# Last batch divided in two parts from the division on, value constants loaded instead of set, and a new order of steps

**Profile.** How to read it: one execution, slowest core, us unless ns; L and a number is a source line. 1 busy time by engine, 2 the same in 40 slices (tenths; PEclk the granted TensorE clock), 3 DMA queues, 4 the chain that set the end, 5 groups by cost and what they waited for, 6 DMA issues and landing times.

```text
span 253.2 us, 3501 instructions
## 1 busy us (share of the span) xinstructions
PE 216.0 (85%) x1219; PEld 107.4 (42%) x1219; DVE 160.0 (63%) x420; ACT 108.3 (43%) x200; POOL 35.9 (14%) x96
## 2 busy tenths in 40 slices
PE   7756956977977999898999999979978789979893
PEld 2424722433931335574434547623333424344441
DVE  2777934298752358986677878567498443256561
ACT  2358203731037488415756564274043283710100
POOL 5505750200050020005000000310000010001000
PEclk9999988997798899999999999999999986999998
DMA  6980503930023500120063010203501210000002
GB/s 179 303 215 4 113 6 124 184 61 0 0 54 127 124 1 1 41 54 0 17 176 58 0 43 1 57 0 132 117 0 39 65 37 0 3 0 3 0 0 83
DMA packets 21959, 15.32 MB, mean 61 GB/s; under 512 B 10501, under 2 KB 21085, under 8 KB 21853
## 3 DMA queue, kind: packets, MB, share of 16 engines
q1 hardware_dynamic: 21940, 15.10, 23.5%
HBM read 9.72 MB, written 5.37 MB: 60 GB/s over the span
## 4 chain that ended last, share of the span: by engine, by line
PE 55%; DVE 26%; ACT 6%; POOL 5%; issue 5%; DMA 1%; POOLq 0%; SPq 0%; DVEq 0%; ACTq 0%
DVE nm L753 10%; PE bank L1066 9%; PE bank L853 7%; PE bank L1001 5%; PE bank L981 5%; PE bank L951 5%; PE bank L910 4%; PE bank L848 4%; PE bank L997 3%; PE bank L891 3%; DVE y L645 3%; DVE st L635 2%; PE bank L1056 2%; POOL rs L439 2%; ACT w L531 2%
## 5 line engine op out<-in xcount | busy, mean ns | idle before, releaser
L753 DVE TENSOR_REDUCE nm<-bank 128x3 f32<-128x462 f32 x88 | 49.6, 619 | 11.7 <-PE bank L951 11.1
L591 ACT ACTIVATE pt<-bank 128x512 f32<-128x512 f32 x64 | 34.8, 596 | 17.8 <-PE bank L981 17.6
L951 PE MATMUL bank<-kA,qs 128*128 128x308 bf16 (+1 forms) x172 | 30.1, 270 | 6.8 <-DVE nm L753 5.9
L827 DVE TENSOR_TENSOR ym<-bank,y3T 128x512 f32<-128x512 f32 x32 | 20.8, 685 | 19.9 <-PE bank L1056 19.9
L848 PE MATMUL bank<-idle 128*128 128x512 bf16 x111 | 30.0, 407 | 3.3 <-DVE idle L630 1.5
L1066 PE MATMUL bank<-ym,ewT 128*128 128x512 f32 x64 | 30.8, 595 | 0.0
L951 PEld LDWEIGHTS bank<-kA,qs 128*128 128x128 bf16 x172 | 12.4, 98 | 29.7 <-DVE nm L753 25.0
L437 POOL TENSOR_SCALAR ve<-mv 128x4 f32<-128x4 f32 x12 | 2.3, 195 | 151.5 <-DVE mv L638 151.1
L981 PE MATMUL bank<-qs,kB 128*128 128x512 bf16 x64 | 21.8, 411 | 1.7 <-ACT ptail L591 0.9
L891 PE MATMUL bank<-y1Tg,y1T 128*128 128x512 f32 x32 | 17.8, 639 | 6.0 <-ACT w L531 6.0
L531 ACT ACTIVATE w<-bank,snsq,sgn 128x512 f32<-128x512 f32 x16 | 12.2, 776 | 15.6 <-DVE rm L662 15.6
(11 more groups left out here) (134 smaller groups left out, 273.0 us busy)
## 6 DMA issues: line engine op xcount, KB each, us to landing
qs<-q_scratch SPq DMA_DIRECT2D x8, 384.0 KB, 4.9
q_scratch<-qpart SPq DMA_DIRECT2D x4, 384.0 KB, 2.4
xs<-in_x_dram SPq DMA_DIRECT2D x4, 256.0 KB, 7.4
q_scratch<-qpart SPq DMA_DIRECT2D x4, 256.0 KB, 2.1
out_dram<-ob SPq DMA_DIRECT2D x4, 256.0 KB, 2.3
kA<-k_scratch SPq DMA_DIRECT2D x8, 120.0 KB, 2.8
kB<-k_scratch SPq DMA_DIRECT2D x8, 120.0 KB, 2.5
kA<-in_k_aug_dram SPq DMA_DIRECT2D x1, 640.0 KB, 6.7
```

The costliest lines, as they stand in the source:

```text
L591: nc.scalar.activation(dst, ST[n % 2][:, :], ACT.Exp).then_inc(exps, 1)
L753: v.tensor_reduce(negated[:, GROUP * g:GROUP * g + heads], MX[n % 2][:, 0:heads * J].rearrange("p (s j) -> p s j", s=heads), AX.X, ALU.max ...
L827: v.tensor_tensor(ym[:, e, :], MX[n % 2][:, :], y3T[:, :], ALU.mult).then_inc(mx_free, 1)
L951: last = mm(MX[n % 2][:, at * J:(at + heads) * J], qs[:, b % 2, a, tile(t)], kA[:, s:s + heads, a, 0:J], start=True, stop=True)
```

**Old kernel.**

| | before |
|---|---|
| time, median of 3 | 253.85 us |
| the profiled execution: time, span | 255.22 us, 253.2 us |
| busy: TensorE, VectorE, ScalarE, GpSimd | 216.0, 160.0, 108.3, 35.9 us |
| share of the chain that ended last: TensorE, VectorE, ScalarE, GpSimd | 55%, 26%, 6%, 5% |
| granted TensorE clock, mean | 0.956 |
| granted clock 36 to 48 us, 60 to 70, 200 to 210, 210 to 220 | 0.86, 0.66, 0.84, 0.82 |
| warming matmuls (line 848) | 111, busy 30.0 us |

**Task.**

```python
def attn(x, gamma):
    sq = jnp.sum(x * x, axis=-1)
    dist_sq = sq[:, :, None] + sq[:, None, :] - 2.0 * jnp.einsum('bie,bje->bij', x, x)
    return softmax(-gamma * jnp.maximum(dist_sq, 0.0)) @ x
def xattn(query, key, value, ...):
    q, k, v = heads(query @ Wq.T + bq), heads(key @ Wk.T + bk), heads(value @ Wv.T + bv)
    scores = q @ k.T / sqrt(8) + slopes * (i - j)
    return merge(softmax(scores) @ v) @ Wo.T + bo
def ffn(h, router_w, router_b, expert_w, expert_b):
    mask = one_hot(top_k(softmax(h @ router_w.T + router_b), 2)).sum(axis=-2)
    return einsum('bse,ehd,bsd->bsh', mask, expert_w, h) + einsum('bse,eh->bsh', mask, expert_b)
x = x + attn(_layernorm(x), gamma)
x = x + xattn(_layernorm(x), ctx, ctx, ...)
x = x + ffn(_layernorm(x), ...)
```

**Patch.** From the division on, the last batch is worked in two parts of 256 tokens, each with a bank of its own (A0, A1; for the output projection ST[0], ST[1]); the other batches stay whole. The constant parts of the value weights vm and vt (zeros and ones), which VectorE set, are loaded by DMA from two new inputs, 8 KB and 4 KB a partition in SBUF and 1.5 MB in all, behind x and ahead of the expert weights; VectorE adds the values and their biases later in its order. The lists of all engines are ordered anew, and WARM holds 91 warming matmuls instead of 111. In the cut diff the lists are shown at the head and, for TensorE, at the end.

```diff
     "gpsimd": """
-        rstd1:0 rstd1:1 weights:0 rstd2:0 rstd1:2 rstd2:1 rstd1:3 rstd3:0 rstd2:2 rstd3:1 rstd2:3 rstd3:2
-        rstd3:3
+        rstd1:0 rstd1:1 rstd2:0 weights:0 rstd1:2 rstd2:1 rstd1:3 rstd2:2 rstd3:0 rstd3:1 rstd2:3 rstd3:2
+        rstd3:3.0 rstd3:3.1
     "scalar": """
-        y1T:0 keys:0 dist:0.0 dist:0.1 soft:0.0 soft:0.1 dist:0.2 dist:0.3 soft:0.2 probs:0.0 probs:0.1 soft:0.3
+        y1T:0 dist:0.0 soft:0.0 dist:0.1 soft:0.1 dist:0.2 soft:0.2 dist:0.3 soft:0.3 keys:0 probs:0.0 probs:0.1
...
     "vector": """
-        stats1:0 y1:0 weights:0 stats1:1 weights:0.1 dist:0.0 dist:0.1 rowmax:0.0 rowmax:0.1 dist:0.2 dist:0.3
-        rowmax:0.2 rowmax:0.3 y1:1 keys:0 stats1:2 keys:0.1 gather:0 y2:0 query:0 dist:1 rowmax:1 maxima:0.0
+        stats1:0 y1:0 stats1:1 dist:0.0 rowmax:0.0 dist:0.1 rowmax:0.1 dist:0.2 weights:0 rowmax:0.2 dist:0.3
+        rowmax:0.3 keys:0 y1:1 stats1:2 gather:0 y2:0 query:0 dist:1 y1:2 rowmax:1 maxima:0.0 maxima:0.1
...
+        stats1:3 mcat:0 gather:1 y2:1 keys:0.1 query:1 dist:2 rowmax:2 maxima:1.0 maxima:1.1 maxima:1.2
...
     "tensor": """
-        y1T:0 keys:0 dist:0 probs:0.0 probs:0.1 probs:0.2 probs:0.3 self:0 y1T:1 y2T:0 query:0 dist:1 probs:1.0
+        y1T:0 dist:0 keys:0 probs:0.0 probs:0.1 probs:0.2 probs:0.3 self:0 y1T:1 y2T:0 query:0 dist:1 probs:1.0
...
-        spread:3.0 spread:3.1 fT:2 experts:3.0 spread:3.2 spread:3.3 experts:3.1 spread:3.4 experts:3.2
-        spread:3.5 spread:3.6 experts:3.3 experts:3.4 spread:3.7 experts:3.5 experts:3.6 experts:3.7 fT:3
+        experts:2.5 route:3.0 y3T:3.1 experts:2.6 route:3.1 experts:2.7 mask:3.0 spread:3.0 spread:3.1 fT:2
+        mask:3.1 spread:3.2 experts:3.0 spread:3.3 spread:3.4 experts:3.1 spread:3.5 experts:3.2 spread:3.6
+        experts:3.3 spread:3.7 experts:3.4 experts:3.5 spread:3.8 spread:3.9 experts:3.6 experts:3.7 spread:3.10
+        spread:3.11 experts:3.8 experts:3.9 spread:3.12 experts:3.10 spread:3.13 experts:3.11 spread:3.14 fT:3.0
+        spread:3.15 experts:3.12 experts:3.13 experts:3.14 experts:3.15 fT:3.1
 WARM = {
-    "y1T:0": 16, "probs:0": 1, "y2T:0": 11, "query:0": 5, "y1T:1": 7, "maxima:0": 4, "probs:1": 11, "y2T:1": 16,
-    "query:1": 1, "scores:0": 1, "y1T:2": 1, "wo:0": 4, "scores:1": 12, "scores:2": 7, "query:3": 2, "wo:2": 3,
-    "scores:3": 3, "spread:2": 1, "wo:3": 3, "y3T:3": 1, "mask:3": 1,
+    "y1T:0": 14, "probs:0": 1, "y1T:1": 9, "y2T:0": 9, "query:0": 2, "probs:1": 16, "maxima:0": 1, "y2T:1": 16,
+    "query:1": 2, "scores:0": 1, "scores:1": 2, "y2T:2": 3, "wo:1.0": 1, "y3T:1.0": 2, "scores:2": 2, "y2T:3": 2,
+    "query:3": 1, "maxima:3": 1, "divide:2.1": 3, "spread:3.0": 3,
 }
-        YMS = [YM] * (B - 1) + [A0]
+        YMS = [(YM,)] * (B - 1) + [(A0, A1)]
+        YVS = [(YV,)] * (B - 1) + [(ST[0], ST[1])]
+        def rows_of(b, p):
+            return range(T) if b < B - 1 else range(2 * p, 2 * p + 2)
+        def span(b, p):
+            return slice(rows_of(b, p)[0] * P, (rows_of(b, p)[-1] + 1) * P)
+            load(vm[:, :, :, :], vm_ones.unsqueeze(1).broadcast_to([P, B, H, 32]), ones_in)
+            load(vt[:, :, :, :, :].rearrange("p b g f c -> p b (g f c)"),
+                 vt_ones.unsqueeze(1).broadcast_to([P, B, G * 2 * 32]), ones_in)
             def weights(b, k):
-                done(v.memset(vm[:, :, :, :], 0.0))
-                done(v.memset(vt[:, :, :, :, :], 0.0))
...
+                done(v.memset(kpart[:, :, :, :], 0.0))
             def values_in():
-                settle()
+                dve.wait_ge(ones_in, 2 * ONE)
-            def select(b, e):
+            def select(b, q):
+                p, e = q // E, q % E
+                at = span(b, p)
...
-                v.tensor_tensor(ym[:, e, :], MX[n % 2][:, :], y3T[:, :], ALU.mult).then_inc(mx_free, 1)
+                v.tensor_tensor(ym[:, e, at], MX[n % 2][:, at], y3T[:, at], ALU.mult).then_inc(mx_free, 1)
-            def experts(b, e):
+            def experts(b, q):
+                p, e = q // E, q % E
+                at = span(b, p)
...
-                last = mm(YMS[b][:, :], ewT[:, e, :], ym[:, e, :], start=False, stop=(e == E - 1))
+                last = mm(YMS[b][p][:, at], ewT[:, e, :], ym[:, e, at], start=False, stop=(e == E - 1))
```

More of the change, by code:

```diff
@@ L45 @@
     "sync": """
-        keys:0 query:0 more_keys:0 mT:0 stats1:1 query:1 divide:0.0 stats1:2 mT:1 query:2 divide:1.0 mT:2
-        stats1:3 query:3 divide:2.0 mT:3 store:0 store:1 store:2 store:3
+        keys:0 query:0 more_keys:0 stats1:1 mT:0 query:1 divide:0.0 mT:1 stats1:2 query:2 divide:1.0 store:0
+        mT:2 stats1:3 query:3 divide:2.0 mT:3 store:1 store:2 store:3.0 store:3.1
     """,
     "gpsimd": """
-        rstd1:0 rstd1:1 weights:0 rstd2:0 rstd1:2 rstd2:1 rstd1:3 rstd3:0 rstd2:2 rstd3:1 rstd2:3 rstd3:2
@@ L57 @@
[L57 to L61, removed]
@@ L62 @@
-        query:3 scores:2.4 scores:2.5 values:2.1 fT:1 scores:2.6 scores:2.7 scores:2.8 scores:2.9 values:2.3
-        mT:3 aoT:2 scores:3.0 scores:3.1 scores:3.2 scores:3.3 y3T:2 scores:3.4 scores:3.5 scores:3.6 values:3.1
-        scores:3.7 mask:2 scores:3.8 scores:3.9 values:3.3 aoT:3 y3T:3 mask:3 fT:2 fT:3
+        y1T:0 dist:0.0 soft:0.0 dist:0.1 soft:0.1 dist:0.2 soft:0.2 dist:0.3 soft:0.3 keys:0 probs:0.0 probs:0.1
+        probs:0.2 probs:0.3 y2T:0 y1T:1 query:0 dist:1 soft:1.0 soft:1.1 probs:1.0 soft:1.2 probs:1.1 probs:1.2
@@ new lines @@
+        soft:1.3 probs:1.3 mT:0 y1T:2 y2T:1 query:1 scores:0.0 scores:0.1 scores:0.2 scores:0.3 dist:2 soft:2.0
+        scores:0.4 scores:0.5 soft:2.1 values:0.1 scores:0.6 scores:0.7 scores:0.8 scores:0.9 probs:2.0
+        probs:2.1 soft:2.2 soft:2.3 values:0.3 probs:2.2 probs:2.3 mT:1 aoT:0 scores:1.0 scores:1.1 scores:1.2
+        scores:1.3 y2T:2 scores:1.4 y3T:0 query:2 scores:1.5 mask:0 y1T:3 values:1.1 dist:3 scores:1.6
+        scores:1.7 soft:3.0 soft:3.1 soft:3.2 fT:0 scores:1.8 scores:1.9 values:1.3 probs:3.0 soft:3.3 probs:3.1
@@ L65 @@
+        aoT:1 probs:3.2 probs:3.3 mT:2 y3T:1 scores:2.0 scores:2.1 scores:2.2 y2T:3 scores:2.3 query:3 mask:1
+        scores:2.4 scores:2.5 scores:2.6 scores:2.7 values:2.1 fT:1 scores:2.8 scores:2.9 mT:3 values:2.3 aoT:2
+        scores:3.0 scores:3.1 scores:3.2 scores:3.3 scores:3.4 y3T:2 scores:3.5 scores:3.6 scores:3.7 scores:3.8
+        mask:2 values:3.1 scores:3.9 values:3.3 aoT:3.0 aoT:3.1 y3T:3.0 y3T:3.1 mask:3.0 fT:2 mask:3.1 fT:3.0
+        fT:3.1
     """,
     "vector": """
-        stats1:0 y1:0 weights:0 stats1:1 weights:0.1 dist:0.0 dist:0.1 rowmax:0.0 rowmax:0.1 dist:0.2 dist:0.3
@@ new lines @@
+        stats1:3 mcat:0 gather:1 y2:1 keys:0.1 query:1 dist:2 rowmax:2 maxima:1.0 maxima:1.1 maxima:1.2
+        maxima:1.3 maxima:1.4 maxima:1.5 maxima:1.6 maxima:1.7 maxima:1.8 maxima:1.9 divide:0.0 maxima:1.10
+        mcat:1 y1:3 divide:0.1 gather:2 wo:0 y2:2 y3:0 route:0 query:2 select:0.0 select:0.1 select:0.2
+        select:0.3 select:0.4 select:0.5 select:0.6 select:0.7 dist:3 maxima:2.0 maxima:2.1 maxima:2.2 rowmax:3
+        maxima:2.3 maxima:2.4 maxima:2.5 store:0 maxima:2.6 divide:1.0 maxima:2.7 maxima:2.8 divide:1.1
@@ new lines @@
+        maxima:2.9 maxima:2.10 mcat:2 wo:1 y3:1 gather:3 y2:3 route:1 query:3 select:1.0 select:1.1 select:1.2
+        select:1.3 select:1.4 select:1.5 select:1.6 select:1.7 maxima:3.0 maxima:3.1 maxima:3.2 maxima:3.3
+        maxima:3.4 maxima:3.5 maxima:3.6 maxima:3.7 maxima:3.8 maxima:3.9 maxima:3.10 mcat:3 store:1 divide:2.0
+        divide:2.1 wo:2 y3:2 route:2 select:2.0 select:2.1 divide:3.0 select:2.2 select:2.3 divide:3.1
+        divide:3.2 select:2.4 divide:3.3 select:2.5 wo:3.0 select:2.6 wo:3.1 y3:3.0 select:2.7 y3:3.1 route:3.0
@@ L81 @@
+        route:3.1 select:3.0 select:3.1 select:3.2 select:3.3 select:3.4 select:3.5 select:3.6 select:3.7
+        store:2 select:3.8 select:3.9 select:3.10 select:3.11 select:3.12 select:3.13 select:3.14 select:3.15
+        store:3.0 store:3.1
     """,
     "tensor": """
-        y1T:0 keys:0 dist:0 probs:0.0 probs:0.1 probs:0.2 probs:0.3 self:0 y1T:1 y2T:0 query:0 dist:1 probs:1.0
-        maxima:0.0 maxima:0.1 probs:1.1 maxima:0.2 maxima:0.3 maxima:0.4 probs:1.2 maxima:0.5 maxima:0.6
-        maxima:0.7 maxima:0.8 probs:1.3 maxima:0.9 maxima:0.10 self:1 mT:0 y1T:2 y2T:1 query:1 scores:0.0
@@ L106 @@
-        spread:3.5 spread:3.6 experts:3.3 experts:3.4 spread:3.7 experts:3.5 experts:3.6 experts:3.7 fT:3
+        y1T:0 dist:0 keys:0 probs:0.0 probs:0.1 probs:0.2 probs:0.3 self:0 y1T:1 y2T:0 query:0 dist:1 probs:1.0
+        maxima:0.0 maxima:0.1 maxima:0.2 probs:1.1 maxima:0.3 probs:1.2 maxima:0.4 maxima:0.5 maxima:0.6
+        probs:1.3 maxima:0.7 maxima:0.8 maxima:0.9 y1T:2 maxima:0.10 self:1 mT:0 y2T:1 query:1 scores:0.0
+        scores:0.1 scores:0.2 scores:0.3 dist:2 values:0.0 maxima:1.0 scores:0.4 maxima:1.1 scores:0.5
@@ new lines @@
+        maxima:1.2 probs:2.0 maxima:1.3 values:0.1 maxima:1.4 scores:0.6 maxima:1.5 probs:2.1 maxima:1.6
```

(104 more changed lines are left out.)

177 lines of the change are left out of this document (85 added, 92 removed).

**After the run.** Faster: a run takes 3.9% less time than it did.

The changed kernel takes 243.57 us (median of 4 runs, 241.58 to 249.13) against 253.12 us for the kernel before beside it: a ratio of 0.9606, with a 95% interval of 0.9497 to 0.9715. The profiled execution of the changed kernel took 244.30 us, with a span of 242.5 us at a mean granted clock of 0.972; that of the kernel before had a span of 253.2 us at 0.956. One of the four executions, 249.13 us at a clock of 0.943, was in a slow state, as some executions of other kernels here are; it is in the median and the highest time, and the ratio and its interval leave such executions out.

A forecast was written before the change was run, and what follows sets the result against it. TensorE was taken to bound most of the kernel, with a chain through several engines deciding at both ends; 4 + 0.7 + 2 + 1 = 7.7 us gained gave 246.2 us, range 240.5 to 251.0.

The forecast's parts named there:

- the head: Start of the kernel: 4 us gained at x1 of batch 0 and about 0.7 us from three fewer warming matmuls.
- the tail: End of the kernel: half batches fill TensorE's idle times and halve the work after the last expert, 2 us net.
- the middle: Between head and tail: reordered, with twenty fewer warming matmuls, 1 us gained, uncertain.
- two visible idle times: Tail: TensorE idles 0.91 us for ao and 0.89 us for the mask; half batches fill such holes.
- fixed costs of twice as many instructions: Tail: doubled fixed costs take some of the gain back, leaving 2 us net.
- the 1 us forecast for the end: Tail after the last expert: the copy, transposes and the 0.69 us addition halve, about 1 us gained.
- the first row maximum: Head, batch 0: it waits behind memsets and keys; it can run near 12 instead of 15.52, some 3.5 us earlier.
- the gain at self: Head: transposes of probs no longer wait for the softmax, so self ends near 25 us instead of 28.0.
- x1 of batch 0: Head: the division follows self at once, so x1 gains 4 us, passed on through query to the first maxima.
- shorter warming ahead of the query: Head, at query:0: three fewer warming matmuls give about 0.7 us.
- The 1.5 MB of loads: Added loads of constants: needed only by the first values, far later than the head.
- twenty fewer warming matmuls: Middle: counted there together with the reordering, 1 us gained, uncertain.
- The rival: Middle: less warming keeps the granted clock low longer, 8 us more, 254 us, no gain; chance 0.25 within 2%.

**Why the prediction was right, and which terms were off.**

The prediction said that the kernel would be 7.7 us faster, at 246.2 us: 4.7 us in the head, 2 in the tail, 1 in the middle. Measured: 9.55 us by the medians (253.12 and 243.57 us), and 8.4 and 8.9 us between runs of each at the same mean granted clock (252.73 and 244.30 us at 0.973 and 0.972; 250.51 and 241.58 us at 0.986). The direction, the range and the three places were right. The shares of the places were not: the head was put about 1 us too high, the tail and the middle some 2 us too low each, so that the sum came so near is in part luck.

**The main cause, about half of the gain, is the division of the last batch into two parts.** With that alone undone, everything else kept, the kernel took 249.05 us instead of 243.57; at the same granted clock (0.972) 248.29 to 249.11 us instead of 244.30, 4.0 to 4.8 us. Putting back the old order of the whole tail as well cost no more (248.59 us), so the order there shows no worth without the parts.

**The tail was forecast at 2 us, and this is the term that was too small: it is worth about 4 us.** The forecast added TensorE's two visible idle times before (0.91 us for the transposes of ao, 0.89 us for the mask) and about 1 us after the last expert, and took some back for the fixed costs of twice as many instructions. The traces of the kernel before and of the changed kernel give 4.1 us, all at a granted clock of 1.00. These are the kernel before's busy times from the last copy of values to the mask, and from there to the last sum (stretch, length, then busy us and count of TensorE, weight loads, VectorE, ScalarE and GpSimd, clock, DMA share, GB/s):

```profile
222.54:237.08 14.54, 12.90 (x54) 6.84 (x54) 9.22 (x26) 1.79 (x3) 1.20 (x2) 1.00 0.00 1
237.08:249.72 12.64, 11.02 (x39) 4.90 (x37) 6.05 (x11) 1.68 (x3) 0.00 (x0) 1.00 0.07 21
```

In the changed kernel the two stretches, cut at the second mask, take 12.99 and 10.79 us, 1.55 and 1.85 us less, and the time from the start of the last sum to the end of the span is 2.77 us instead of 3.48. So the 1 us forecast for the end was 0.7, and it is the filling of the waits that was sized too small.

The forecast read the waits from the idle time, although warming matmuls stood in the same gaps and count as busy: three ahead of the projection and one ahead of each of two later steps. In the first stretch before, TensorE is idle for 1.64 us, and the four warming matmuls recorded from 225.53 us and at 231.46 us take another 1.19. In the run with a whole last batch, which has no warming there until behind the mask, the wait shows as it is: from the last copy of values to the mask it takes 15.04 us, in which TensorE works for 11.83 and is idle for 3.21 us: 0.48 us for ao, 1.26 us for the layer norm and the larger part of 1.82 us for the mask. With two parts TensorE is idle there for 0.21 us, and warming takes 0.59: while one half is with VectorE, GpSimd or ScalarE, the other half or the experts of batch 2 are on TensorE. From the mask to the last sum the whole batch takes 13.44 us and the halves 10.79, because the first half's spreads begin (at 228.42 us) before the second half's mask is computed (at 228.94). With the 0.70 us at the end, 2.05, 2.65 and 0.70 us make the 5.4 us between these two traces. Some 0.8 us of them is granted clock: behind its idle times the undivided tail ran for some 3.5 us at half clock, and with the old order of the tail put back, at a clock of 1.00, the mask to the last sum took 12.65 us, not 13.44.

**The head was forecast at 4.7 us and gave about 3.6 us.** The mechanism was the one named, that the first row maximum waits for the memsets of the constants: it moved from 15.52 to 11.98 us, and with VectorE's memsets put back it stood at 15.77 us, right behind the last of them. What was too large was the gain at self, the matmuls that follow the softmax: forecast to end near 25 us, they began at 22.18 and ran past 26 us, since keys and the copies of kf now stand ahead of the transposes of probs. So x1 of batch 0 came 2.8 us earlier, not 4. With shorter warming ahead of the query, and a granted clock of 1.00 from 36 to 48 us instead of 0.86, the lead was 3.9 us when q is split (40.63 and 36.70 us), and 3.4 us at the first maxima. With the whole old head put back the kernel was 3.6 us slower at equal clock (245.15 and 241.58 us). How much of it the loads give without the new order is open: with the memsets alone put back the loss was 1.5 us at nearly equal clock and 3.6 us by the medians. The 1.5 MB of loads hurt nothing that these traces show.

**The middle was forecast at 1 us, uncertain, and gave 2.7 to 2.8 us.** With the old order and warming of the middle put back, the runs at equal clock were that much slower (247.01 and 244.30 us, 244.38 and 241.58 us). The forecast spoke of twenty fewer warming matmuls in the middle; nine of the twenty are there, five in the head and six in the tail. With only these nine put back, the loss was 1.0 to 1.6 us at equal clock, and 2.1 us between two traces that were level at 101 us and at a granted clock of 1.00 from there on. So about half of this gain is warming that outlasted its wait: with the old counts 12 warming matmuls held the first scores of batch 1 back by 1.6 us, and 4 more helped to make x2 of batch 0 2.4 us late. What in the new order gives the other half was not tried.

**The rival, that the clock would stay low longer in the middle with less warming, did not come in these runs.** In the two traces the mean granted clock from 60 to 100 us is 0.87 with 111 warming matmuls and 0.87 with 91; only the place of the dip moved. Over whole runs the changed kernel had mean clocks of 0.972, 0.978, 0.986 and, in its slowest run of 249.13 us, 0.943; the kernel before had 0.949 to 0.993 in its twenty runs beside the experiments, so low clocks come with either number. With the old warming in the middle no run was below 244 us.

The three stretches add up to 9.6 to 11.8 us (the head 3.6, the middle 2.7 to 2.8, the tail 3.3 to 5.4 by all pairs of runs at nearly equal clock), the whole to 8.4 and 8.9 us. They share waits, and the intervals of the ratios are 0.5 to 1.7% to each side, so the shares are known to about 1.5 us and not better.

**What to carry to other kernels.**

At the end of a kernel nothing is left to fill the waits of a serial chain, and here two halves with a bank each gave more than the idle time suggested: price the chain from end to end, and count warming matmuls in its gaps as waiting, not as work. Filler work in an in-order queue must be shorter than the wait that it fills, since what it runs over goes straight to the chain. Constants that an engine sets at the start belong in a load when the first step of the critical chain queues behind them.
